# Nine reordering edits in a two-stage mixture kernel: ScalarE copies, one tile load, router steps, the opening and one adapter product

## The chip, the cores and the metric

The kernel runs on one core of a Trainium2 chip. The metric is the device time of one execution in microseconds, as the median of several executions. Engines are named PE (TensorE), ACT (ScalarE), DVE (VectorE), POOL (GpSimd) and SP (SyncE, whose queue issues most DMAs).

## What is computed

The input x holds 2048 tokens of 1024 features in fp32 (8 rows of 256; one adapter index per row). A gated feed-forward layer with low-rank adapters comes first, then a router with eight experts, of which each token takes two; the result is added to x.

```python
def lora_add(base, inp, A, B):                     # A, B chosen per row by itok
    t = einsum('bri,bni->bnr', Ab, inp)
    return base + einsum('bor,bnr->bno', Bb, t) * 0.5
gate = lora_add(x @ W_gate.T, x, A_gate, B_gate)   # 1024 -> 2752
up   = lora_add(x @ W_up.T,   x, A_up,   B_up)
y    = lora_add((silu(gate) * up) @ W_down.T, silu(gate) * up, A_down, B_down)
logits = y @ W_g + b_g                             # 8 experts
top2   = top_k(logits, 2)
out = x + mean over top2 of relu(y @ W_e + b_e)
```

## The kernel before, in words

Every fp32 operand is split into a high and a low part, and a product is three matmuls (high by high, high by low, low by high; lines 1840 to 1842, in mm3). Splitting is the work of the other engines: ACT copies the high part (w_hi, a_hi, d_hi, b_hi, x_hi), DVE or POOL subtracts it to get the low part (w_lo, a_lo, b_lo, x_lo on DVE, d_lo on POOL). Weight matrices are multiplied by a Strassen-like scheme of seven products, which need sums of weight blocks (mix_w on POOL) and of x blocks (x0_t1 to x0_t4 on DVE, in the opening).

The tokens go in two groups g of 1024. For each group the gate/up stage runs 21 pairs q of column blocks. Pair q has seven products j of twelve 512-column matmuls (product), in the PSUM banks bk to bk+3 (bk is 0 or 4). The adapters enter as lora1_out: two 256-column matmuls each (line 1886), added into a bank that a product has filled. ACT copies banks to SBUF (e_copy, k = 0 to 3), which releases the next product into the same bank (semaphore s_ec); DVE adds the copies and the banks (c_add), then silu and gated make the activations, which go to a scratch area in HBM (act_store). The last pair, q = 20, and a half unit end the stage. The adapter factors of two pairs (number p) come by a gather on POOL's queue (gather_b), are split by b_hi (ACT, line 1135) and b_lo (DVE, line 1140), for w = 0 and 1 and t = 0 and 1.

In the down stage the activations are loaded back (load_a, one tile per piece, FT<-act_scratch), split by a_hi (ACT, line 973) and a_lo (DVE, line 977), and multiplied by the down weights (d_hi, d_lo) in 39 pieces m, in seven stages of five pieces, with four short remainder pieces (rem). At the end of a stage DVE adds PSUM banks to SBUF tiles (d_add, line 1324), and the next stage's matmuls into these banks wait for it.

The router's logits are dot products on DVE against a broadcast row of the router weights. A step is one instruction with an accumulator (l_step, line 1381; 64 steps o per group, four per loaded row; l_step1, line 1394, 64 steps k on the eight y tiles of the first group's second half, while group 1's gate/up stage runs). load_wb and load_wb1 fetch the weight rows, load_y fetches y tile t for l_step1 steps 8t to 8t+7. l_sum and choice then add the halves and the bias and pick two experts. The expert stage follows: tokens are grouped by expert and multiplied in blocks.

The order of each engine's work is written by hand: every step is added to its engine's list with a key, a position on PE's axis of products (op(g, n): n = 0 to 148 are gate/up products, op_m(g, m) the pieces of the down stage, two units apart; early(us) turns a time in the opening into a key), and each list is sorted by key. An engine takes its steps strictly in that order, and each step waits for the semaphores that its operands need. SP's list issues the loads and stores in the same way.

What the change touches: the keys of constants(False) on SP (the tables of indices that adapter_rows and adapter_rows2 read on DVE to make the gather lists), of adapter_rows2 and x0_t1 (DVE, opening), of b_hi and b_lo (before: `op(g, 14 * p) - 1.6` for t = 0, w = 0), of a_hi for the first two tiles of a group's down stage and d_hi for its first weight piece, of l_step (l_key), of load_y, and the place of one lora1_out with the c_add that reads its bank.

Of the kernel before, what the change touches and what calls it, by code (L numbers as in the profile page):

```python
# [103 lines left out]
def op(g, n):  # L104
    return g * OPS + n
# [37 lines left out]
def build(nc, xp, xn, wp, agu, bgu, bdn, itok, wgt, wgb, bg, we, be, cst_f, cst_i, ident_d, ut_d, out):  # L143
# [6 lines left out]
    with ctx:  # L150
# [177 lines left out]
        def pe_op(g, n):  # L328
            return g * OPS + n + 1
# [296 lines left out]
        sp.add(-40, load_w0, 0, 0)  # L626
        for k in range(4):
            sp.add(-39 + k, load_b11, k)
        sp.add(-35.5, constants, False)
        sp.add(-35, load_w0, 1, 0)  # L630
        sp.add(-34, load_w0, 0, 1)
        for j, (o, h) in enumerate([(2, 0), (2, 1), (1, 0), (1, 1), (3, 0), (3, 1)]):
# [58 lines left out]
        def l_key(g, o):  # L691

            if o < 32:
                m = 10 + o // 2
            else:
                m = 26 + sum(o - 32 >= n for n in (2, 6, 10, 14, 18, 22, 26, 30))
            return op_m(g, m) + 2.3 + 0.001 * o

        for g in range(NG):
# [2 lines left out]
        def l1_key(k):  # L702
            return op(1, 12.6 + 2 * k)

        for k in range(64):
            sp.add(l1_key(k - 2) + 1.2, load_wb1, k)
            if k % 8 == 0:
                sp.add(l1_key(k - 1) + 0.5, load_y, k // 8)
        for n in range(17):
            sp.add(op(1, 16.3 + 7 * n), copy_x, n)  # L710

# [489 lines left out]

        def c_add(e, g, q, k):
            bk = 4 * (q % 2)
            e.wait_ge(s_pe, pe_op(g, pos(g, q, [4 if q < 2 else 1, 6, 6, 6][k])))
            e.wait_ge(s_ec, ec_of(g, 4 * q + [1, 3, 4, 2][k]))
            if q == 0 and k == 0:
                e.wait_ge(s_yst, 16 * 2)
                e.wait_ge(s_xl, 30)
            if q == 1 and k == 0:
                if g:  # L1210
                    e.wait_ge(s_yst, 16 * 4)
                else:
                    e.wait_ge(s_c, 4)
                    e.wait_ge(s_xl, 16)
                    e.wait_ge(s_xp, 4)
            if (q % 2 and q > 1 and k == 0) or (q == 20 and k == 2):
                e.wait_ge(s_st, 16 * 7 * (g * 10 + q // 2))
            if q % 2 == 0 and q:
                e.wait_ge(s_mu, g * 44 + 4 * (q // 2))
            e.tensor_tensor(c_tile(q, k), tile(E_T + [0, 2, 0, 1][k]), PS[:, bk + [1, 2, 3, 0][k], :],  # L1220
                            ALU.add).then_inc(s_c, 1)
# [220 lines left out]
        for g in range(NG):  # L1442
# [9 lines left out]
                act.add(key, w_hi, g, n)  # L1452
                dve.add(op(1, -1.88 + 0.01 * n) if g and n < 4 else key + 0.13, w_lo, g, n)
            for m in range(NM):
                act.add(op_m(g, m) - 3.97, d_hi, g, m)
            for jj in range(35):
                key = op_m(g, FIRST_M[jj // 5] + jj % 5) - 3.95
                if jj < 3:
                    key = op(g, [144.2, 144.3, 149.4][jj])
                act.add(key, a_hi, g * 35 + jj)  # L1460
                dve.add(key + 0.2, a_lo, g * 35 + jj)
            for k in range(4):
# [19 lines left out]
            for p in range(11):  # L1482
                for t in range(2):
                    for w in range(2):
                        if p == 0:
                            key = op(g, [2.9, 5.9][w]) if g else early([34.0, 39.0][w])
                        else:
                            key = op(g, 14 * p) + [[-1.6, 4.3], [0.1, 4.3]][t][w]
                        act.add(key + 0.01 * t, b_hi, g, p, t, w)
                        dve.add(key + 0.01 * t + 0.005, b_lo, g, p, t, w)  # L1490
            for i in range(4):
# [11 lines left out]
            for q in range(NP):  # L1503
                for k in range(4):
                    if (g, q) == (0, 0):
                        act.add(early(48.9 if k == 0 else 52.5 + 0.1 * k), plain_silu, k)
                        continue
                    key = 9.2 if g and q == 1 and k == 0 else when_at(g, q, [0, 2, 3, 5][k]) + 1.05
                    act.add(op(g, key), e_copy, g, q, k)
                    due = op(g, when_at(g, q, [4 if q < 2 else 1, 6, 6, 6][k]) + [1.1, 1.05, 1.1, 1.15][k])  # L1510
                    dve.add(due, c_add, g, q, k)
                    if q % 2 == 0 and (q < 20 or k < 2):
                        act.add(due + (1.6 if q < 20 else 0.35), silu, g, q, k)
                    if q % 2:
                        dve.add(due + 0.3, gated, g, q, k)
                    elif q == 20 and k >= 2:
                        dve.add(due + 0.3, gated, g, q, k - 2)
# [27 lines left out]
        dve.add(stage_end(1, 6) + 1.21, l_add, 2)  # L1545
        dve.add(stage_end(1, 6) + 1.22, choice, 3)
        for h in range(2):
            dve.add(early(15.1 + 0.1 * h), x0_t1, h)
            dve.add(early(29.0 + 0.1 * h), x0_t2, h)
            dve.add(early(37.0 + 0.1 * h), x0_t3, h)  # L1550
            dve.add(early(37.5 + 0.1 * h), x0_t4, h)
# [123 lines left out]
                                   op0=ALU.mult, op1=ALU.add).then_inc(s_idx, 1)  # L1675

        dve.add(early(7.5), adapter_rows)
        dve.add(early(14.9), adapter_rows2)

        EP = PS[:, 1, 0:4]  # L1680
        RKV = PS[:, 7, 0:136].rearrange("p (t e) -> p t e", e=8)
# [155 lines left out]
        def _(e):  # L1837
# [52 lines left out]
            def product(g, q, j):  # L1890

                bk = 4 * (q % 2)
                ec = ec_of(g, 4 * q)
                n = pos(g, q, j)
                e.wait_ge(s_lo, lo_of(g, n))
                if j == 0:
                    if q >= 2:
                        e.wait_ge(s_c, g * 85 + 4 * (q - 1))
                    elif g:
                        if q:  # L1900
                            e.wait_ge(s_ev, 28 * g)
                        else:
                            e.wait_ge(s_ev, ev_of(g - 1, 5, 3))
                    m = main1(g, n, "B11", bk, True, True)
                elif j == 1:
                    m = main1(g, n, "B21", bk + 1, True)
                    if q >= 2:
                        m = lora1_out(g, q, 0, 0, bk + 1)
                elif j == 2:
                    if q == 1:  # L1910
                        e.wait_ge(s_t1l, 4 * g + 2)
                    m = main1(g, n, "T1", bk + 2, True, True)
                elif j == 3:
                    e.wait_ge(s_ec, ec + 1)
                    m = main1(g, n, "T2", bk, False, True)
                elif j == 4:
                    e.wait_ge(s_ec, ec + 2)
                    m = main1(g, n, "B22", bk + 2, False)
                    if q < 2:
                        m = lora1_out(g, q, 0, 0, bk + 1)  # L1920
                elif j == 5:
                    e.wait_ge(s_ec, ec + 3)
                    m = main1(g, n, "T3", bk, False, True)
                else:
                    if q == 1:
                        e.wait_ge(s_t1l, 4 * g + 4)
                    main1(g, n, "T4", bk + 3, True)
                    lora1_out(g, q, 0, 1, bk + 2)
                    e.wait_ge(s_ec, ec + 4)
                    lora1_out(g, q, 1, 1, bk)  # L1930
                    m = lora1_out(g, q, 1, 0, bk + 3)
                m.then_inc(s_pe, 4 if (g, n) == (0, 10) else 1)
# [433 lines left out]
```

## Time and profile before

| | |
|---|---|
| median of 3 runs | 1832.73 us (1832.62 to 1834.29) |
| the profiled execution | 1832.88 us, its span 1831.1 us |
| granted TensorE clock | 0.998 over the span |
| PE busy | 1809.7 us (99%), 8588 matmuls |
| DVE / ACT / POOL busy | 1247.5 (68%) / 754.1 (41%) / 1090.9 us (60%) |
| group 0: gate/up to 444, down stage to 691 | |
| group 1: gate/up to 1124, down stage to 1361 | |
| expert stage | 1390 to 1831, PE busy 429.8 us |

The rows below are lines of views of this profiled execution. A line of the timeline gives the start in us from the span's beginning, the duration in us, engine, line of the kernel, operation, tile written and read with their shapes, the number of instructions joined in it, and in brackets the idle time of that engine just before it with what ended it. The ends of matmuls are modelled: a 512-column matmul is shown as 0.39 us though the next may start 0.23 after it.

### The profile page before, as it was taken

The page shows a single profiled execution, that of the slowest core. Times are in us where ns is not written, and L with a number is a line of the kernel's source. Part 1 is how long each engine was busy: PE and PEld are TensorE (multiplying, and loading weights), DVE is VectorE, ACT ScalarE, POOL GpSimd, SP SyncE. Part 2 cuts the span into 40 slices and gives each one's busy share as a digit, 9 for nine tenths or more (in the row PEclk, how much of TensorE's full clock was granted, in tenths as well). Part 3 has the DMA queues.
Part 4 walks back from the last instruction along what each step waited for, and adds up shares of the span by engine and source line. Part 5 has one row for each costly group of instructions (what it writes and reads, how often), then busy time and mean ns, then how long its engine had stood idle before and what let it go on. Part 6 is the DMA issues. An engine that isn't in the chain of part 4 may idle for free. (4 is left out here: it accounts for less than half of the span.)

```text
span 1831.1 us, 25229 instructions
## 1 busy us (share of the span) xinstructions
PE 1809.7 (99%) x8588; PEld 1505.7 (82%) x8588; DVE 1247.5 (68%) x1491; ACT 754.1 (41%) x1197; POOL 1090.9 (60%) x712
## 2 busy tenths in 40 slices
PE   9999999999999999999999999999999999999997
PEld 7788888888888888888888888888888888888886
DVE  8978888875567897888888886477788743234400
ACT  6544444344543336444434444443323333333332
POOL 2788888873434454556655543444434777777764
PEclk9999999999999999999999999999999999999999
DMA  6566667645577655555666655576636875667643
GB/s 232 171 235 216 207 213 237 233 135 178 177 248 245 226 177 180 180 179 181 201 204 206 202 185 191 193 261 220 220 110 194 245 193 150 146 186 196 150 104 48
DMA packets 128973, 350.34 MB, mean 191 GB/s; under 512 B 15296, under 2 KB 17216, under 8 KB 128576
## 3 DMA queue, kind: packets, MB, share of 16 engines
q1 hardware_dynamic: 110896, 286.94, 46.0%
q0 software_dynamic: 17952, 61.75, 14.0%
q8 instruction: 77, 1.26, 0.3%
q14 instruction: 48, 0.39, 0.1%
HBM read 267.49 MB, written 90.05 MB: 195 GB/s over the span
## 5 line engine op out<-in xcount | busy, mean ns | idle before, releaser
L1840 PE MATMUL PS<-R,ring 128*128 128x512 f32 (+1 forms) x1804 | 707.9, 392 | 3.9 <-DVE R L1023 1.2
L1841 PE MATMUL PS<-R,ring 128*128 128x512 f32 (+1 forms) x1804 | 703.0, 390 | 0.0
L1842 PE MATMUL PS<-R,ring 128*128 128x512 f32 (+1 forms) x1804 | 702.5, 389 | 0.0
L1840 PEld LDWEIGHTS PS<-R,ring 128*128 128x128 f32 x1804 | 339.0, 188 | 73.3 <-issue 4.3
L1842 PEld LDWEIGHTS PS<-R,ring 128*128 128x128 f32 x1804 | 338.7, 188 | 71.6
L1841 PEld LDWEIGHTS PS<-R,ring 128*128 128x128 f32 x1804 | 339.2, 188 | 65.7
L825 POOL TENSOR_TENSOR ring<-raw,ring 128x1024 fp32r<-128x1024 f32 x78 | 192.5, 2468 | 268.5 <-ACT ring L964 268.4
L1840 PE MATMUL PS<-ring,R 128*128 128x512 f32 x592 | 231.7, 391 | 1.7 <-DVE FT L1324 1.7
L1841 PE MATMUL PS<-ring,R 128*128 128x512 f32 x592 | 230.9, 390 | 0.0
L1842 PE MATMUL PS<-ring,R 128*128 128x512 f32 x592 | 230.4, 389 | 0.0
L804 POOL DMA_INDIRECT brw<-in_bgu,idx_b x88 | 95.1, 1080 | 225.7 <-DVE R L1140 189.2
L977 DVE TENSOR_TENSOR R<-FT,R 128x1024 fp32r<-128x1024 f32 x70 | 156.7, 2241 | 89.6 <-ACT R L973 89.3
L957 DVE TENSOR_TENSOR ring<-FT,ring 128x512 fp32r<-128x512 f32 x164 | 169.9, 1046 | 56.8 <-ACT ring L953 55.6
L1832 DVE CAST R<-raw 128x1024 fp32r<-128x1024 f32 x56 | 67.6, 1207 | 183.2 <-PE PS L1842 162.6
L953 ACT ACTIVATE ring<-FT 128x512 fp32r<-128x512 f32 x164 | 103.1, 631 | 211.7 <-PE PS L1842 120.5
L964 ACT ACTIVATE ring<-raw 128x1024 fp32r<-128x1024 f32 x78 | 82.7, 1060 | 247.4 <-PE PS L1842 175.2
L957 DVE TENSOR_TENSOR ring<-raw,ring 128x512 fp32r<-128x512 f32 x131 | 157.4, 1209 | 16.9 <-ACT ring L953 16.5
L953 ACT ACTIVATE ring<-raw 128x512 fp32r<-128x512 f32 x131 | 82.3, 631 | 189.6 <-PE PS L1842 144.2
L891 POOL TENSOR_TENSOR ring<-ytp,ring 128x512 fp32r<-128x512 f32 x72 | 103.9, 1520 | 71.2 <-ACT ring L1576 71.2
L1840 PEld LDWEIGHTS PS<-ring,R 128*128 128x128 f32 x592 | 111.2, 188 | 25.3 <-DVE FT L1324 2.5
L1842 PEld LDWEIGHTS PS<-ring,R 128*128 128x128 f32 x592 | 111.1, 188 | 23.7
L1220 DVE TENSOR_TENSOR FT<-FT,PS 128x512 f32<-128x512 f32 x164 | 107.9, 679 | 30.9 <-PE PS L1886 30.1
(196 smaller groups left out, 2393.5 us busy)
## 6 DMA issues: line engine op xcount, KB each, us to landing
raw<-in_wp SPq DMA_DIRECT2D x122, 512.0 KB
act_scratch<-FT SPq DMA_DIRECT2D x140, 256.0 KB, 5.0
FT<-act_scratch SPq DMA_DIRECT2D x70, 512.0 KB, 4.0
raw<-in_we SPq DMA_DIRECT2D x64, 512.0 KB
ytp<-in_wgb SPq DMA_DIRECT2D x96, 256.0 KB, 4.7
raw<-wt_scratch SPq DMA_DIRECT2D x40, 512.0 KB
out<-in_xn SPq DMA_DIRECT2D x17, 512.0 KB, 5.6
y_scratch<-FT SPq DMA_DIRECT2D x7, 1024.0 KB, 6.1
```

Of the source, the lines that this page charges most:

```text
L804: e.indirect_dma_start(out=brw[0:96, j * 512:(j + 1) * 512], out_offset=None, in_=bgu.rearrange("(r a) n -> r (a n)", a=2), in_offset=ioa( ...
L825: e.tensor_tensor(slot2(n, 1), pair(raw_t(i)), slot2(n, 0), ALU.subtract).then_inc(s_lp, 1)
L891: e.tensor_tensor(ring_t(b % 2, 1)[:, c], ytp[:, c], ring_t(b % 2, 0)[:, c], ALU.subtract).then_inc(s_tlo if n else s_tl0, 1)
L953: e.activation(slot(op(g, n), 0), w_src(g, n), ACT.Copy).then_inc(s_hi, 4 if (g, n) == (0, 10) else 1)
L957: e.tensor_tensor(slot(op(g, n), 1), w_src(g, n), slot(op(g, n), 0), ALU.subtract).then_inc(s_lo, 4 if (g, n) == (0, 10) else 1)
L964: e.activation(slot2(n, 0), pair(raw_t(i)), ACT.Copy).then_inc(s_hi, 2)
L977: e.tensor_tensor(a_ring(j, 1), raw_a(j), a_ring(j, 0), ALU.subtract).then_inc(s_al, 1)
L1220: e.tensor_tensor(c_tile(q, k), tile(E_T + [0, 2, 0, 1][k]), PS[:, bk + [1, 2, 3, 0][k], :], ALU.add).then_inc(s_c, 1)
L1832: link(e.tensor_copy(s_w_t(ex, k, 0), raw_t(i)))
L1840: e.matmul(out_, hi, whi, start=start, stop=False, skip_group_check=True)
L1841: e.matmul(out_, hi, wlo, start=False, stop=False, skip_group_check=True)
L1842: return e.matmul(out_, lo, whi, start=False, stop=stop, skip_group_check=True)
```

## The change

SP: the two small tables are issued behind one more weight load; load_y is moved 0.15 of a product ahead. DVE: adapter_rows2 and x0_t1 change places in the opening; the logits' steps of the first 32 come at 2.5 per piece instead of 2, and in the second 32 none at piece 31, and 5, 5, 4 at pieces 32, 33, 34. ACT: b_hi for t = 0, w = 0 goes behind the bank copy e_copy(q, 3) of the pair before; a_hi of the first two tiles goes behind the last adapter factors, and d_hi of the first piece behind e_copy(20, 3). PE: in pair 0 of group 1 the adapter part of bank bk+1 (called C11) moves from behind product j = 4 to behind j = 5, and its c_add waits for that.

```diff
--- before.py
+++ after.py
@@ -626,7 +626,7 @@
         sp.add(-40, load_w0, 0, 0)
         for k in range(4):
             sp.add(-39 + k, load_b11, k)
-        sp.add(-35.5, constants, False)
+        sp.add(-34.5, constants, False)
         sp.add(-35, load_w0, 1, 0)
         sp.add(-34, load_w0, 0, 1)
         for j, (o, h) in enumerate([(2, 0), (2, 1), (1, 0), (1, 1), (3, 0), (3, 1)]):
@@ -691,9 +691,9 @@
         def l_key(g, o):
 
             if o < 32:
-                m = 10 + o // 2
-            else:
-                m = 26 + sum(o - 32 >= n for n in (2, 6, 10, 14, 18, 22, 26, 30))
+                m = 10 + 2 * o // 5
+            else:
+                m = 26 + sum(o - 32 >= n for n in (2, 6, 10, 14, 18, 18, 23, 28))
             return op_m(g, m) + 2.3 + 0.001 * o
 
         for g in range(NG):
@@ -705,7 +705,7 @@
         for k in range(64):
             sp.add(l1_key(k - 2) + 1.2, load_wb1, k)
             if k % 8 == 0:
-                sp.add(l1_key(k - 1) + 0.5, load_y, k // 8)
+                sp.add(l1_key(k - 1) + 0.35, load_y, k // 8)
         for n in range(17):
             sp.add(op(1, 16.3 + 7 * n), copy_x, n)
 
@@ -1201,7 +1201,7 @@
 
         def c_add(e, g, q, k):
             bk = 4 * (q % 2)
-            e.wait_ge(s_pe, pe_op(g, pos(g, q, [4 if q < 2 else 1, 6, 6, 6][k])))
+            e.wait_ge(s_pe, pe_op(g, pos(g, q, [(5 if q == 0 else 4) if q < 2 else 1, 6, 6, 6][k])))
             e.wait_ge(s_ec, ec_of(g, 4 * q + [1, 3, 4, 2][k]))
             if q == 0 and k == 0:
                 e.wait_ge(s_yst, 16 * 2)
@@ -1452,11 +1452,11 @@
                 act.add(key, w_hi, g, n)
                 dve.add(op(1, -1.88 + 0.01 * n) if g and n < 4 else key + 0.13, w_lo, g, n)
             for m in range(NM):
-                act.add(op_m(g, m) - 3.97, d_hi, g, m)
+                act.add(op_m(g, m) - (3.97 if m else 3.9), d_hi, g, m)
             for jj in range(35):
                 key = op_m(g, FIRST_M[jj // 5] + jj % 5) - 3.95
                 if jj < 3:
-                    key = op(g, [144.2, 144.3, 149.4][jj])
+                    key = op(g, [145.2, 145.3, 149.4][jj])
                 act.add(key, a_hi, g * 35 + jj)
                 dve.add(key + 0.2, a_lo, g * 35 + jj)
             for k in range(4):
@@ -1485,7 +1485,7 @@
                         if p == 0:
                             key = op(g, [2.9, 5.9][w]) if g else early([34.0, 39.0][w])
                         else:
-                            key = op(g, 14 * p) + [[-1.6, 4.3], [0.1, 4.3]][t][w]
+                            key = op(g, 14 * p) + [[-0.93, 4.3], [0.1, 4.3]][t][w]
                         act.add(key + 0.01 * t, b_hi, g, p, t, w)
                         dve.add(key + 0.01 * t + 0.005, b_lo, g, p, t, w)
             for i in range(4):
@@ -1507,7 +1507,7 @@
                         continue
                     key = 9.2 if g and q == 1 and k == 0 else when_at(g, q, [0, 2, 3, 5][k]) + 1.05
                     act.add(op(g, key), e_copy, g, q, k)
-                    due = op(g, when_at(g, q, [4 if q < 2 else 1, 6, 6, 6][k]) + [1.1, 1.05, 1.1, 1.15][k])
+                    due = op(g, when_at(g, q, [(5 if q == 0 else 4) if q < 2 else 1, 6, 6, 6][k]) + [1.1, 1.05, 1.1, 1.15][k])
                     dve.add(due, c_add, g, q, k)
                     if q % 2 == 0 and (q < 20 or k < 2):
                         act.add(due + (1.6 if q < 20 else 0.35), silu, g, q, k)
@@ -1545,7 +1545,7 @@
         dve.add(stage_end(1, 6) + 1.21, l_add, 2)
         dve.add(stage_end(1, 6) + 1.22, choice, 3)
         for h in range(2):
-            dve.add(early(15.1 + 0.1 * h), x0_t1, h)
+            dve.add(early([14.0, 15.1][h]), x0_t1, h)
             dve.add(early(29.0 + 0.1 * h), x0_t2, h)
             dve.add(early(37.0 + 0.1 * h), x0_t3, h)
             dve.add(early(37.5 + 0.1 * h), x0_t4, h)
@@ -1675,7 +1675,7 @@
                                    op0=ALU.mult, op1=ALU.add).then_inc(s_idx, 1)
 
         dve.add(early(7.5), adapter_rows)
-        dve.add(early(14.9), adapter_rows2)
+        dve.add(early(13.4), adapter_rows2)
 
         EP = PS[:, 1, 0:4]
         RKV = PS[:, 7, 0:136].rearrange("p (t e) -> p t e", e=8)
@@ -1916,11 +1916,13 @@
                 elif j == 4:
                     e.wait_ge(s_ec, ec + 2)
                     m = main1(g, n, "B22", bk + 2, False)
-                    if q < 2:
+                    if q < 2 and (g, q) != (1, 0):
                         m = lora1_out(g, q, 0, 0, bk + 1)
                 elif j == 5:
                     e.wait_ge(s_ec, ec + 3)
                     m = main1(g, n, "T3", bk, False, True)
+                    if (g, q) == (1, 0):
+                        m = lora1_out(g, q, 0, 0, bk + 1)
                 else:
                     if q == 1:
                         e.wait_ge(s_t1l, 4 * g + 4)
```

## Rows read from the trace of the kernel before

**Rows 1.** PE's waits by line waited for: us in total, times, longest.
```profile
PE PS L1840 <- DVE FT L1324: 1.7, 2, 0.8
PE PS L1886 <- ACT FT L1195: 1.5, 2, 0.7
PE PS L1886 <- DVE R L1140: 1.4, 2, 1.1
```

**Rows 2.** Timeline of the opening, ACT and DVE (start, us, engine, line, operation).
```profile
8.42 0.17 DVE L1661 CAST loraf<-lorai 128x8 f32<-128x8 int32 x1
...
8.93 1.27 ACT L953 ACTIVATE ring<-raw 128x512 fp32r<-128x512 f32 x2 [1.15 <-DMA raw<-in_wp]
...
10.84 1.06 ACT L1007 ACTIVATE R<-FT 128x1024 fp32r<-128x1024 f32 x1 [0.64 <-DMA FT<-in_xp]
...
23.55 1.23 DVE L1011 TENSOR_TENSOR R<-FT,R 128x1024 fp32r<-128x1024 f32 x1 [0.27 <-ACT R L1007]
```

**Rows 3.** Timeline at three groups of six adapter matmuls (PE) and one ACT copy.
```profile
301.33 1.05 PE L1886 MATMUL PS<-R 96*128 96x256 f32 x6
...
340.46 0.63 ACT L1135 ACTIVATE R<-brw 96x512 fp32r<-96x512 f32 x1 [3.40 <-DMA brw<-in_bgu,idx_b]
...
341.61 1.28 PE L1886 MATMUL PS<-R 96*128 96x256 f32 x6
...
940.54 0.88 PE L1886 MATMUL PS<-R 96*128 96x256 f32 x6
```

**Rows 4.** Timeline at the end of gate/up: PE in group 0, PE and ACT in group 1.
```profile
442.31 0.50 PE L1886 MATMUL PS<-R 96*128 96x256 f32 x2
...
444.12 0.40 PE L1840 MATMUL PS<-R,ring 128*128 128x512 f32 x1
...
1119.18 1.06 ACT L973 ACTIVATE R<-FT 128x1024 fp32r<-128x1024 f32 x1 [4.53 <-DMA FT<-act_scratch]
...
1120.79 0.39 PE L1842 MATMUL PS<-R,ring 128*128 128x512 f32 x1
...
1123.34 0.40 PE L1840 MATMUL PS<-R,ring 128*128 128x512 f32 x1
```

**Rows 5.** Down stage, group 0: timeline of DVE, POOL and PE; last, DVE busy, 529 to 556.6.
```profile
657.29 3.23 DVE L1381 CUSTOM_DVE_ANT_0 FT<-FT,ytp 128x512 f32<-128x512 f32 x1
...
661.19 0.50 PE L1840 MATMUL PS<-ring,R 128*128 128x512 f32 x1 [0.83 <-DVE FT L1324]
...
680.89 1.30 POOL L739 TENSOR_TENSOR FT<-raw 128x512 f32<-128x512 f32 x1 [3.49 <-DMA raw<-in_wp]
...
682.30 1.29 DVE L1363 TENSOR_TENSOR msk<-oh 128x32 bf16<-128x32 bf16 x1
...
683.51 2.47 DVE L1324 TENSOR_TENSOR FT<-FT,PS 128x512 f32<-128x512 f32 x4
...
684.76 0.39 PE L1840 MATMUL PS<-ring,R 128*128 128x512 f32 x1
...
529.00:556.60 27.60, 22.52 (x32) 1.00 0.87 298
```

**Rows 6.** Timeline of pair 0 of group 1, ACT and PE.
```profile
718.10 0.60 ACT L1195 ACTIVATE FT<-PS 128x512 f32<-128x512 f32 x1
...
718.41 0.40 PE L1886 MATMUL PS<-R 96*128 96x256 f32 x2
```

**Rows 7.** Timeline around the load of y tile 4: DVE, SP's queue, PE.
```profile
919.43 0.69 DVE L1394 CUSTOM_DVE_ANT_0 FT<-FT,ytp 128x512 f32<-128x512 f32 x1
...
921.74 0.58 SPq L600 DMA_DIRECT2D FT<-y_scratch  x1
...
926.43 0.69 DVE L1394 CUSTOM_DVE_ANT_0 FT<-FT,ytp 128x512 f32<-128x512 f32 x1 [4.00 <-DMA FT<-y_scratch]
...
928.36 0.39 PE L1842 MATMUL PS<-R,ring 128*128 128x512 f32 x1
...
935.10 0.39 PE L1840 MATMUL PS<-R,ring 128*128 128x512 f32 x1
```

## The prediction

> **What bounds the kernel now.** I read the shares of busy time first: TensorE (PE) 1809.7 of 1831.1 us, 99%. Only the gaps in PE's stream can be won, some 20 us in all, and each edit is worth the gap it closes, if what came next on PE isn't late too. So the second view is PE's waits [rows 1]: short waits, mostly twice each, once per token group. The listed releasers cover VectorE (DVE) adds, ScalarE (ACT) copies and DVE's low halves of adapter factors. The third view is the timeline around each gap. Two paces turn gaps into prices. A 512-column matmul starts every 0.227 us: its row says 0.39, but the next starts 0.227 later, as the starts of any unstalled product show. An adapter matmul (256 columns) takes 0.12: six in a row end, start to start, after 0.72, though their row at 940.54 says 0.88 [rows 3]. A broken stream costs more than its listed idle, since the time to the next start counts. The granted clock is 0.998 over the run, the 2.4 GHz level, so no term for the clock stands in the sum.
>
> From 1390 us on, the expert stage runs on PE without waits. Whatever is gained before arrives at the end in full, and PE's order makes each gain add to the others.
>
> **The opening (constants, adapter_rows2, x0_t1).** The two small tables are issued behind one more 512 KB weight load. Before, they had landed by 8.42, where DVE's cast reads them; that weight load was released at 8.93 [rows 2]. So the index rows come 0 to 0.5 us later (8.93 less 8.42), and behind them the gathers that use them, the ACT and DVE work on what is gathered, and PE's wait on DVE's adapter factors, of 1.1 us [rows 1], the third line. The weights come earlier, but PE then stands before the next product anyway, which waits for the x tile that landed at 10.84 [rows 2]. The new order of the DVE pieces gains nothing: the DVE row at 23.55 shows idle time in front, waiting for ACT, so its earlier work was not the limit. I take the middle: **-0.25** (-0.5 to 0).
>
> **ACT copies ahead of adapter factors (b_hi, b_lo).** ACT waits 3.40 us for the gathered factor at 340.46 and only then frees the bank copy that PE's last adapter matmuls need. Six of them take 1.28 there and 1.05 at 301.33, against 0.88 unstalled [rows 3]: 0.17 and 0.40, and the starts behind them say 0.18 and 0.39. With the copy first, both go: **+0.55** (0.4 to 0.57). Moved along is b_lo on DVE; its reader is the adapter matmul one product and more later, about 8 us, which covers it; without that cover the 0.55 would be lost again.
>
> **ACT copies ahead of the act loads (a_hi 0 and 1, d_hi 0).** At the end of gate/up ACT waits for the reload of the activations: 4.53 us until 1119.18 in group 1. Behind a_hi stand the adapter factors and the bank copies. PE's last two plain matmuls and six adapter matmuls take from 1120.79 to 1123.34, 2.55, where 0.23 + 0.72 = 0.95 is due: 1.6. In group 0 from 442.31 to 444.12, 1.81 for 0.72: 1.09 [rows 4]. The factors' copies now stand ahead of both a_hi, and the last bank copy ahead of d_hi, but still behind a_hi. In group 1 it ends at 1119.18 + 1.06 + 0.60 = 1120.84, and its reader, after one plain and two adapter matmuls, is due at 1120.79 + 0.23 + 0.24 = 1121.26: 0.4 to spare, if the load lands where it does; group 0 has more. I take both waits as gone, **+2.7**; the low end, for a load that is later, keeps about half of each, 1.5. d_hi is 0.6 later, far ahead of its first reader in the down stage; without that room it would cost the 0.6.
>
> **Logits' steps (l_key).** Each step is a DVE instruction of 0.68, 0.61 start to start. The new keys put two or three of them behind each of the first pieces, none behind piece 31, and 5, 5, 4 behind 32 to 34. So the four that stand ahead of the adds of stage 5 go; the last of them took 3.23 instead of 0.68, since GpSimd (POOL) was at work beside it (657.29) [rows 5]. PE waits for those adds at 661.19 and once in group 1, the two of 1.7 us together in the first line of [rows 1]. The idle of 0.83 at 661.19 counts from a modelled end, so start to start the wait costs 0.83 + 0.39 - 0.23 = 0.99, and the first matmul behind it takes 0.50 instead of 0.39, 0.11 more [rows 5]. Group 1: nothing late follows (the later add is reached with room): **+1.1** (1.0 to 1.1). Group 0: behind the gain stands the next wait. The last stage's first matmul of its remainder starts at 684.76 and needs the add that starts at 683.51 and takes 0.68 (four make 2.47) [rows 5]: done at 684.19, 0.57 in advance. DVE in front of it is filled with the steps that were moved back and with the logits' sum and choice, so it comes forward by 0 to 0.5 only, while PE would come by 1.1. The mixing of weights on POOL (1.30 an instruction, four in a row from 680.89, released by a load that PE's progress frees) comes forward with PE and lies then beside the sum's and choice's small adds. One such add at 682.30 took 1.29, about the whole POOL instruction, where 0.19 would do. Gain 1.1, one more such catch 1.2: **-0.1** (+1.1 with no catch, -1.3 with two).
>
> These rows agree with a rule that speaks against the change: the Trainium skill, "SBUF — State Buffer", section "Who interferes with whom", says that VectorE and GpSimd share a port pair as an exclusive lock and that a VectorE instruction with two SBUF inputs contends with a GpSimd one that reads SBUF. By it every catch would last until POOL's instruction ends, and the term of group 0 would lie at its low end if both small adds began inside one.
>
> **The y tile (load_y).** SP's queue held the y load for t=4 behind an activation store. It was issued at 921.74; its last reader had started at 919.43 and taken 0.69, so 920.2 was possible. DVE waited for it until 926.43 (4.00), late by more than PE's room: from 928.36 to 935.10 PE has 25 matmuls, 5.68 at pace, and took 6.74 [rows 7]. Coming 1.5 us earlier covers the 1.06: **+1.0** (0.7 to 1.05). The load passes only that store here; the stores wait some 1.5 us longer, and their tiles are written again about 9 us later. Without that room DVE's add there would be late by the same 1.5.
>
> **C11 (adapter part in j=5).** ACT's bank copy at 718.10 + 0.60 = 718.70 releases product j=5. The two adapter matmuls at 718.41 filled that wait [rows 6]; now they stand behind it, 2 x 0.12: **-0.25** (to 0, if the copy comes earlier with the factors' other order). The add that waits for this product comes one product later, with room.
>
> **The sum.** -0.25 + 0.55 + 2.7 + 1.1 - 0.1 + 1.0 - 0.25 = 4.75 us. From the profiled execution's own 1832.88 that gives 1828.13; the median of the runs is 0.15 below it, so **1828.0**. All low ends: -0.5 + 0.4 + 1.5 + 1.0 - 1.3 + 0.7 - 0.25 = 1.55, 1831.2. All high ends: 0.57 + 2.7 + 1.1 + 1.1 + 1.05 = 6.5, 1826.2.
>
> **Rivals.**
> (1) Full collision in group 0: both small adds are caught by the mixing, which lowers that term by 1.2, to -1.3, and the sum to 3.55: 1829.2. For it: 682.30. Against: the sum's adds are short and may slip between two POOL instructions.
> (2) The second act load is late: the bank copy behind a_hi finds its 0.4 us used up, half of each wait returns, -1.2, and with the opening's worst another -0.25: a sum of 3.3 to 3.55, 1829.2 to 1829.4. With (1) besides, 1830.6. For it: ACT's waits of about 4 us for these loads [rows 4].
> (3) No collision: group 0 gives 1.1 too: 1826.8.
> (4) Slower, one mechanism: DVE's debt in the first half of the down stage. Six steps more by piece 22 are 6 x 0.61 = 3.7 us; between 529 and 556.6 DVE was busy 22.52 of 27.60 [rows 5], 5.1 idle. Each added step caught by POOL costs 3.23 - 0.68 = 2.55 more. From one caught step on (6.2 against 5.1) the next low halves of the activations are late for PE; with two caught it is 3.7 in each group: 4.75 - 7.4 = -2.7, 1835.4, and from there on slower than before; with three it is 6.2 in each group, -7.7, 1840.4. Against: the idle time shows that three steps fit, and POOL's conversions there already catch the activations' low halves instead.
> (5) The reordering does not do what it says: a wait of the same length reappears behind each moved copy, because the transfers land when they did. Then 1832.5.
>
> **How the numbers follow.** Forecast (1827 to 1829.2) 0.55; (1) 0.13; (2) 0.14; (3) 0.09; (4) 0.05; (5) 0.04. About 0.2% (3.7 us, so 1829.06) is what a measurement of this kernel can tell from no change. Faster by more: most of the forecast and (3), 0.61. Slower by more: (4) with three caught, 0.04. Same: 0.35. The range goes from 1826.0 to 1831.0, the bounds of the sum rounded outward; it leaves out (4) and (5).
>
> **What would show it.** Each gap above in the new trace: adapter matmuls at 0.12 apart near 301, 341, 443 and 1122; no PE wait on DVE adds near 661 and 1340; 25 matmuls in 5.7 near 930; the wait before j=5 longer by 0.24; the cast of the tables at 8.4 to 8.9. Wrong would be: ACT still waiting for act loads ahead of the last bank copy, DVE's sum and choice each over 1 us near 680, or new PE waits on low halves between 530 and 660.

## The result, and the profile after

The changed kernel takes 1829.13 us (median of 13 runs, 1827.06 to 1831.19); the kernel before, on the same chips, 1833.80 (13 runs, 1832.62 to 1836.09). The ratio is 0.9972, 95% interval 0.9964 to 0.998: 4.7 us less by the medians, 3.7 to 6.6 by the interval. The forecast was 4.75 less; its 1828.0 lies 1.1 lower than the measured time since the kernel before took 1832.73 in the three runs then at hand. The sum met the difference, but several of its terms missed in directions that cancel, and only the runs behind it show which.

The profiled execution of the changed kernel took 1828.97 us, its span 1827.2. First PE's waits (engine and line waited for, us in total, times, longest), which answer to [rows 1]:

```profile
PE PS L2176 <- DVE FT L1653: 1.5, 1, 1.5
PE PS L1840 <- DVE ring L957: 1.4, 1, 1.4
PE PS L1840 <- DVE FT L1324: 1.3, 2, 0.9
PE PS L1840 <- issue: 1.1, 2, 1.0
PE PS L1886 <- DVE R L1140: 0.9, 1, 0.9
...
PE PS L1840 <- ACT FT L1195: 0.3, 1, 0.3
```

The two waits of adapter matmuls on ACT's bank copies (1.5 us) are gone, and one of the two on DVE's factors. The line "L1840 <- DVE FT L1324", PE waiting for d_add, is still there twice with 1.3 us. The two of before, near 661 and 1340, are gone as forecast; these are two others, as the timeline shows. The moves of ACT work came out as planned. At the end of gate/up, in group 0 and in group 1, the six adapter matmuls now run in one piece (answers to [rows 4]):

```profile
439.38 1.06 ACT L973 ACTIVATE R<-FT 128x1024 fp32r<-128x1024 f32 x1 [2.98 <-DMA FT<-act_scratch]
440.35 0.58 ACT L1195 ACTIVATE FT<-PS 128x512 f32<-128x512 f32 x1
...
441.78 0.88 PE L1886 MATMUL PS<-R 96*128 96x256 f32 x6
442.50 0.40 PE L1840 MATMUL PS<-R,ring 128*128 128x512 f32 x1
...
1118.48 1.06 ACT L973 ACTIVATE R<-FT 128x1024 fp32r<-128x1024 f32 x1 [3.71 <-DMA FT<-act_scratch]
1119.44 0.58 ACT L1195 ACTIVATE FT<-PS 128x512 f32<-128x512 f32 x1
...
1120.14 0.88 PE L1886 MATMUL PS<-R 96*128 96x256 f32 x6
1120.86 0.40 PE L1840 MATMUL PS<-R,ring 128*128 128x512 f32 x1
```

The bank copy ends at 1120.02. The row of six starts at 1120.14, and the matmuls in it that need the bank which the copy frees come 0.24 later, at 1120.38. So 0.36 us is left there, against the 0.4 of the forecast.

The y tile (answers to [rows 7]):

```profile
919.22 1.68 DVE L1394 CUSTOM_DVE_ANT_0 FT<-FT,ytp 128x512 f32<-128x512 f32 x1
...
920.98 0.33 SPq L600 DMA_DIRECT2D FT<-y_scratch  x1
...
924.06 1.19 DVE L1394 CUSTOM_DVE_ANT_0 FT<-FT,ytp 128x512 f32<-128x512 f32 x1 [1.95 <-DMA FT<-y_scratch]
```

The load is issued right behind its last reader, which happened to take 1.68 here, and lands at 924.06 instead of 926.43; no PE wait is left between 927 and 935.

Now the new wait. DVE, POOL and PE at the adds of stage 2 in group 0:

```profile
552.70 0.68 DVE L1381 CUSTOM_DVE_ANT_0 FT<-FT,ytp 128x512 f32<-128x512 f32 x1
553.25 2.41 POOL L825 TENSOR_TENSOR ring<-raw,ring 128x1024 fp32r<-128x1024 f32 x1 [2.16 <-ACT ring L964]
...
553.31 2.90 DVE L1381 CUSTOM_DVE_ANT_0 FT<-FT,ytp 128x512 f32<-128x512 f32 x1
...
556.14 2.47 DVE L1324 TENSOR_TENSOR FT<-FT,PS 128x512 f32<-128x512 f32 x4
...
556.87 0.50 PE L1840 MATMUL PS<-ring,R 128*128 128x512 f32 x1 [0.90 <-DVE FT L1324]
```

The third step behind this piece starts 0.06 us after POOL's d_lo and ends 0.55 us after it, at 556.21: it is caught, which from here on means that a DVE instruction lasts until a POOL instruction beside it has ended. At its usual 0.68 it would have ended at 553.99, and the adds would have been 2.2 us earlier. It is the step that the new keys put there. Another third step had been caught 11 us before:

```profile
542.26 2.51 POOL L825 TENSOR_TENSOR ring<-raw,ring 128x1024 fp32r<-128x1024 f32 x1 [2.06 <-ACT ring L964]
...
542.43 2.89 DVE L1381 CUSTOM_DVE_ANT_0 FT<-FT,ytp 128x512 f32<-128x512 f32 x1
...
545.26 1.22 DVE L977 TENSOR_TENSOR R<-FT,R 128x1024 fp32r<-128x1024 f32 x1
...
548.75 3.41 DVE L977 TENSOR_TENSOR R<-FT,R 128x1024 fp32r<-128x1024 f32 x1
```

In the kernel before, DVE had idle time ahead of the same two a_lo:

```profile
544.79 2.59 DVE L977 TENSOR_TENSOR R<-FT,R 128x1024 fp32r<-128x1024 f32 x1 [1.15 <-ACT R L973]
...
550.23 2.85 DVE L977 TENSOR_TENSOR R<-FT,R 128x1024 fp32r<-128x1024 f32 x1 [0.49 <-ACT R L973]
```

So the added steps and the first catch used up the idle time in front of a_lo, and the second catch stood behind all of it, right ahead of the adds. In group 1 of this execution two steps were caught as well (1220.94 and 1226.65, 2.89 and 2.87 us), but not one behind the last a_lo, and PE did not wait.

The second d_add wait is in the last stage of group 0, where [rows 5] had 0.57 us of room:

```profile
679.67 0.19 DVE L1407 TENSOR_TENSOR Lg<-Lg,bg_s 128x32 f32<-128x32 f32 x1
...
681.40 1.28 POOL L742 TENSOR_TENSOR FT<-FT,raw 128x512 f32<-128x512 f32 x1
681.44 1.28 DVE L1363 TENSOR_TENSOR msk<-oh 128x32 bf16<-128x32 bf16 x1
...
682.64 1.87 DVE L1324 TENSOR_TENSOR FT<-FT,PS 128x512 f32<-128x512 f32 x3
...
683.46 0.47 PE L1840 MATMUL PS<-ring,R 128*128 128x512 f32 x1 [0.43 <-DVE FT L1324]
```

As before, one small add of the choice is caught, and none of the sum's. The third place is product j=5 of pair 0 in group 1, where C11 was moved (answers to [rows 6]):

```profile
715.92 1.15 ACT L1135 ACTIVATE R<-brw 96x512 fp32r<-96x512 f32 x2 [1.56 <-DMA brw<-in_bgu,idx_b]
...
717.62 0.60 ACT L1195 ACTIVATE FT<-PS 128x512 f32<-128x512 f32 x1
...
718.31 0.47 PE L1840 MATMUL PS<-R,ring 128*128 128x512 f32 x1 [0.95 <-issue]
```

ACT stands 1.56 us for gathered factors, then makes the copy that j=5 needs. It is the arrangement that the change removes in later pairs (b_hi ahead of a bank copy), left in place for this one.

To see stretches of all runs together, I took the start of the same matmul (by its number in PE's order) in each profiled execution, and how far it lies from the same matmul in the execution of [rows 1 to 7]. The table gives what each stretch adds to that difference, in us; minus is faster. The stretches end at the times given for the kernel before. Their cuts lie in unstalled parts, so that each holds one term of the sum.

```
stretch (ends at)      factors  end gu0  stage2  stage5/6  rem g0  j=5    y      end gu1  stage2  stage5/6
                       352      449      565 g0  681 g0    690     723    937    1129     1241 g1 1363 g1
changed                -0.58    -1.13     1.17   -1.41      0.65    1.01  -1.07  -1.60     0.00   -1.45
changed again          -1.13    -1.13     0.00   -1.41      0.56    0.51  -1.07  -1.60     1.38   -1.44
  two steps per piece  -0.59    -1.13     0.00   -1.41      0.76    0.63  -1.07  -1.60     0.00   -1.45
  copy first           -0.61    -1.13     0.00   -1.41      0.50   -0.21  -1.07  -1.60     1.22   -1.44
  both                 -0.56    -1.13     0.00   -1.41      0.62   -0.21  -1.07  -1.60     0.00   -1.45
  C11 back             -0.57    -1.13     0.00   -1.41      0.66    0.65  -1.07  -1.60     1.19   -1.45
  three steps          -0.56    -1.13     1.73   -1.41      0.60    0.95  -1.07  -1.60     1.70   -1.45
  both, sum late       -0.58    -1.13     0.00   -1.41     -0.02   -0.21  -1.07  -1.60     0.00   -1.45
  and C11 back         -0.57    -1.13     0.00   -1.41     -0.02   -0.21  -1.07  -1.60     0.00   -1.45
before, + act loads    -0.35    -1.13     0.00   -0.01     -0.02    0.70   0.44  -1.60     0.00   -0.05
before, + logits       -0.43    -0.05     1.76   -1.41      0.56    0.58   0.25  -0.37     1.28   -1.45
before, + y tile       -0.30    -0.03     0.00   -0.02      0.00    0.49  -1.07  -0.71     0.00   -0.04
before, + factors      -0.56    -0.02     0.00    0.02      0.00    0.46   1.14  -0.29     0.00   -0.03
```

Left out are the opening (to 54), which lies anywhere from -0.73 to 1.06, a place near 1080, where adapter matmuls wait for DVE's factors in some executions (0 to 0.75), 0.13 near 940 in one execution, and the expert stage (within 0.2 of nothing). The first column runs from 54 to 352 and holds two things more than the waits of [rows 3]: in "changed again" -0.53 near 75, where PE did not stand before a bank copy as in the others, and in "before, + y tile" 0.3 near 181. Most entries agree to 0.1 us between executions; those that don't are waits on a race of two engines or on a transfer.

The kernel before is one execution too. The runs that lack an edit show the same waits longer or shorter than it does: near 1122 by up to 0.71, before j=5 and at the y tile by up to 0.70 and 1.14. So an entry is the worth of an edit against that one execution, and not against a usual one.

### The profile page after: what moved, and what is told of

Same layout as the page of the kernel before. It is cut to its first block, busy times and chain, and to the rows that moved or that the text cites. A ratio compares the mean times of both kernels' runs of the same rounds, so it can differ in the third digit from the quotient of the medians.

```text
span 1827.2 us, 25229 instructions
## 1 busy us (share of the span) xinstructions
PE 1807.6 (99%) x8588; PEld 1506.0 (82%) x8588; DVE 1253.7 (69%) x1491; ACT 754.6 (41%) x1197; POOL 1091.6 (60%) x712
## 4 chain that ended last, share of the span: by engine, by line
PE 88%; DVE 5%; issue 3%; DMA 2%; POOL 1%; ACT 1%; SPq 0%; DVEq 0%; POOLq 0%; ACTq 0%
PE PS L1840 27%; PE PS L1841 27%; PE PS L1842 27%; PE PS L1886 2%; PE PS L1969 2%; PE PS L2203 2%; DVE R L977 1%; DVE ring L957 1%; DVE FT L1381 1%; PE PS L1873 0%; DMA FT<-y_scratch 0%; DMA raw<-wt_scratch 0%; DVE FT L1244 0%; DVE FT L1324 0%; DVE FT L1394 0%
## 5 line engine op out<-in xcount | busy, mean ns | idle before, releaser
L1840 PE MATMUL PS<-R,ring 128*128 128x512 f32 (+1 forms) x1804 | 707.6, 392 | 4.4 <-DVE ring L957 1.4
L1840 PEld LDWEIGHTS PS<-R,ring 128*128 128x128 f32 x1804 | 339.2, 188 | 73.5 <-issue 4.3
L1840 PE MATMUL PS<-ring,R 128*128 128x512 f32 x592 | 231.4, 391 | 1.3 <-DVE FT L1324 1.3
L957 DVE TENSOR_TENSOR ring<-raw,ring 128x512 fp32r<-128x512 f32 x131 | 165.2, 1269 | 12.3 <-ACT ring L953 11.8
L1840 PEld LDWEIGHTS PS<-ring,R 128*128 128x128 f32 x592 | 111.1, 188 | 24.4 <-DVE FT L1324 1.3
L1842 PEld LDWEIGHTS PS<-ring,R 128*128 128x128 f32 x592 | 111.1, 188 | 23.4
L1841 PEld LDWEIGHTS PS<-ring,R 128*128 128x128 f32 x592 | 111.2, 188 | 21.6
```

The source lines that it names most:

```text
L957: e.tensor_tensor(slot(op(g, n), 1), w_src(g, n), slot(op(g, n), 0), ALU.subtract).then_inc(s_lo, 4 if (g, n) == (0, 10) else 1)
L1840: e.matmul(out_, hi, whi, start=start, stop=False, skip_group_check=True)
L1841: e.matmul(out_, hi, wlo, start=False, stop=False, skip_group_check=True)
L1842: return e.matmul(out_, lo, whi, start=False, stop=stop, skip_group_check=True)
```

## The experiments

All runs were timed beside the kernel before. Ratios are against it, with 95% intervals.

**The changed kernel once more**, no edit.

> The changed kernel unedited, as the base of the runs beside it. Theory A: the new PE wait near 557 (0.90 us, on the adds of stage 2) comes from one logits step that starts within 0.1 us of POOL's d_lo and is caught in most executions: 0.5 to 1.0 us of wait again at that place, and another wait of about 1.0 before product j=5 near 718. Rival B: it is a steady lack of DVE time: the wait is there in both groups (near 557 and near 1232). Time 1829 us, 4 to 5.5 below the kernel before.

1828.85 us, ratio 0.9972 (0.9961 to 0.9982). The wait near 557 is gone in this execution, and the same wait stands in group 1:

```profile
1228.81 2.65 POOL L825 TENSOR_TENSOR ring<-raw,ring 128x1024 fp32r<-128x1024 f32 x1 [2.52 <-ACT ring L964]
...
1229.12 2.88 DVE L1381 CUSTOM_DVE_ANT_0 FT<-FT,ytp 128x512 f32<-128x512 f32 x1
...
1231.94 2.47 DVE L1324 TENSOR_TENSOR FT<-FT,PS 128x512 f32<-128x512 f32 x4
...
1232.67 0.50 PE L1840 MATMUL PS<-ring,R 128*128 128x512 f32 x1 [1.04 <-DVE FT L1324]
```

The wait before j=5 is shorter than 1 us here (0.51 in the table, against 1.01). So neither expectation held as written: the catch is neither always near 557 nor in both groups. In group 0 the step behind the last a_lo now started 0.10 us ahead of POOL's d_lo, and it was POOL that took longer (2.86 instead of 2.41):

```profile
552.51 0.68 DVE L1381 CUSTOM_DVE_ANT_0 FT<-FT,ytp 128x512 f32<-128x512 f32 x1
...
552.61 2.86 POOL L825 TENSOR_TENSOR ring<-raw,ring 128x1024 fp32r<-128x1024 f32 x1 [2.33 <-ACT ring L964]
```

Over the five executions with the new keys of the first half (table) PE waits at these adds in one group in four of them, and in both in one.

**Two steps per piece in the first half.**

```diff
-                m = 10 + 2 * o // 5
+                m = 10 + o // 2
```

> The changed kernel, with the first 32 logits steps back at two per piece. Both theories: the wait near 557 is gone (1.09 us). Theory A (what is won in group 0 is swallowed before product j=5 near 718, where ACT's bank copy stands behind the gathered factors): the time falls by less than half of that, 0 to 0.5 us, and the wait before j=5 grows. Rival B (gains before that point add to the end, and the gap near 718 is only the moved adapter part): the time falls by 1.0 to 1.1 us.

1827.56 us, ratio 0.9965 (0.9951 to 0.9979), 1.3 us below the changed kernel beside it. The stretches of stage 2 are at 0.00 in both groups. Theory A of that text, that group 0's gain would be swallowed before j=5, fell: that stretch is 0.63 here, as in the unedited runs, not larger, so what is won before it passes through. The two timed medians alone do not tell 1.3 from 0.5; the table does.

**The bank copy first.**

```diff
-                            key = op(g, [2.9, 5.9][w]) if g else early([34.0, 39.0][w])
+                            key = op(g, [2.9, 6.06][w]) if g else early([34.0, 39.0][w])
```

> The changed kernel, with b_hi of pair 0, w=1 in group 1 moved behind the bank copy e_copy(1,0,2) (key 5.9 to 6.06). Theory A: the wait of 0.95 us before product j=5 near 718 goes, and the time falls by 0.6 to 1.2 us (there are 0.57 us of room at the next bank copy, near 727). Rival B (the wait is due to the moved adapter part, not to the gather): the wait stays and the time is the same within 0.3 us.

1828.09 us, ratio 0.9967 (0.9955 to 0.9979). ACT now makes the copy before it turns to the factors, and PE runs on:

```profile
714.05 0.60 ACT L1195 ACTIVATE FT<-PS 128x512 f32<-128x512 f32 x1
714.54 1.14 ACT L1135 ACTIVATE R<-brw 96x512 fp32r<-96x512 f32 x2
...
715.63 0.39 PE L1842 MATMUL PS<-R,ring 128*128 128x512 f32 x1
715.85 0.39 PE L1840 MATMUL PS<-R,ring 128*128 128x512 f32 x1
```

The stretch falls from 0.51 and 1.01 in the two executions of the changed kernel to -0.21, by 0.7 to 1.2 us. C11 stays where the change put it, so the wait is shown to come from the factors ahead of the copy, and not from C11.

**Both edits.**

> The changed kernel with both edits: two steps per piece in the first half, and the bank copy ahead of the gathered factors. Theory A: now the gain at 557 passes the place near 718: 1.5 to 2.3 us faster than the changed kernel. Rival B: the first edit alone, 1.0 to 1.1 us.

1825.81 us, ratio 0.9953 (0.994 to 0.9967), 3.0 below the changed kernel beside it. The two gains add; the rest of the 3.0 is within the spread of the opening.

**The parts of the change one by one, each on the kernel before.** The edits are those of the diff ahead of the prediction: a_hi and d_hi; l_key; load_y; the key of b_hi. The edits of the opening were not run alone.

> The kernel before, with only the moves of a_hi 0 and 1 and d_hi 0. My sum: 2.7 us faster, the waits at the last bank copies gone in both groups (1.1 near 443, 1.4 to 1.6 near 1122). Rival: what is won in group 0 is lost again at the adds of the last stage (684) or before product j=5 near 718, so only group 1's 1.4 arrives.

1831.64 us, ratio 0.9984 (0.9975 to 0.9993): 3.1 by the medians. The table has 1.13 and 1.60, 2.73 together. The adds of the last stage take nothing back (-0.01 and -0.02). Before j=5 this execution lost 0.70, where the two below without a gain in group 0 lost 0.49 and 0.46, so at most 0.2 of group 0's 1.13 can have gone there. The rival fell.

> The kernel before, with only the new places of the logits' steps. My sum: 1.1 in group 1 and -0.1 net in group 0, 1.0 us faster. Rival, from the runs before this one: a step behind pieces 10 to 16 is caught by POOL ahead of the adds of stage 2 in one group of the two, 1.1 us lost, while the adds of stage 5 give 1.1 to 1.5 in each: 0.5 to 1.5 us faster, with a wait of about 0.9 near 557 or near 1235 that the kernel before does not have.

1833.29 us, ratio 0.9988 (0.9979 to 0.9997): 1.4 less by the medians. Both sides of the rival's account are there: the adds of stage 5 and the short wait behind give 1.41 and 1.45, and stage 2 loses 1.76 and 1.28, in both groups in this execution. The remainder of group 0 takes 0.56 back. By these stretches the edit cost this execution 0.7, while the medians show a gain: the 11 runs lie from 1829.76 to 1835.34, and how many of them were caught in no group, in one or in both is not known.

> The kernel before, with only load_y ahead of the activation store. My sum: 1.0 us faster, all of it between 928 and 935. Rival (the load waits for its last reader anyway, or the stores behind it are late): no change, within 0.3 us, or a wait about 9 us later.

1832.76 us, ratio 0.9992 (0.9983 to 1.0001); the table has 1.07 in that stretch and no wait 9 us later. Without this edit the stretch lay at 0 to 1.14 (four executions with the old key, the kernel before's own being the best of them), with it at -1.07 each time.

> The kernel before, with only the adapter factors of t=0, w=0 behind the bank copy. My sum: 0.55 us faster, 0.18 near 301 and 0.39 near 341, nothing in group 1. Rival: DVE's low halves of the factors, moved with them, become late for the adapter matmuls in group 1, where the logits' steps now stand ahead of them: 0.3 us or more lost there, no gain in sum.

1834.86 us, ratio 0.9998 (0.9989 to 1.0007): no gain can be measured. The stretch is -0.56, against -0.30 to -0.43 in the three runs on the kernel before that lack the edit: 0.1 to 0.3 us. In those the wait for gathered factors was shorter at 301 and 341, or lay elsewhere. With the y tile's edit alone the six matmuls near 301 and 341 run in 0.88, and those near 181 are late:

```profile
179.58 0.63 ACT L1135 ACTIVATE R<-brw 96x512 fp32r<-96x512 f32 x1 [3.32 <-DMA brw<-in_bgu,idx_b]
...
180.81 1.20 PE L1886 MATMUL PS<-R 96*128 96x256 f32 x6
```

With the edit no execution shows such a wait near 181, 301 or 341. So it does what it is for, but the execution of [rows 3] had more of these waits than the others.

**C11 back behind j=4**, on the changed kernel.

```diff
-                    if q < 2 and (g, q) != (1, 0):
+                    if q < 2:
...
-                    if (g, q) == (1, 0):
-                        m = lora1_out(g, q, 0, 0, bk + 1)
```

> The changed kernel, with the adapter part C11 and its c_add back behind product j=4. My sum: 0.25 us faster than the changed kernel, as the two adapter matmuls fill the wait for the bank copy again: between 700 and 722 PE loses 0.24 less. Rival: the copy's landing, which differs from run to run by 0.5 us in the unedited kernels, hides it: no difference beyond that.

1827.72 us, ratio 0.9964 (0.995 to 0.9978). The stretch is 0.65; with C11 moved it is 0.51 to 1.01. A price of 0.24 can be neither shown nor excluded so.

**Three steps per piece**, on the changed kernel: the suspected cause made larger.

```diff
-                m = 10 + 2 * o // 5
+                m = 10 + o // 3
```

> The changed kernel, with three logits steps behind each of the first pieces instead of two or three. Theory A (a step caught by POOL ahead of the adds of stage 2, by the extra steps in front of them): the wait at these adds comes in both groups, 1.2 to 1.8 us each, 1.2 to 2.5 us slower than the changed kernel. Rival (the catch is luck of start times, not of the number of steps): as the changed kernel, one wait of 1.2 in one group.

1831.13 us, ratio 0.9982 (0.9973 to 0.9992). Both groups are caught, 1.73 and 1.70; in group 1:

```profile
1232.47 2.40 POOL L825 TENSOR_TENSOR ring<-raw,ring 128x1024 fp32r<-128x1024 f32 x1 [2.16 <-ACT ring L964]
1232.54 2.88 DVE L1381 CUSTOM_DVE_ANT_0 FT<-FT,ytp 128x512 f32<-128x512 f32 x1
...
1236.69 0.50 PE L1840 MATMUL PS<-ring,R 128*128 128x512 f32 x1 [1.41 <-DVE FT L1324]
```

With two steps per piece, in eight executions (the kernel before's among them), PE waits at the adds of stage 2 in no group of sixteen; with two or three, in six of ten; with three, in two of two. Single steps are caught with two per piece as well (1218.08 and 1223.78 in group 1 of the run with two steps per piece, 2.88 and 2.87 us), but not right ahead of the adds. The number of steps in front of the adds is the cause, and the start times decide within it.

**The sum and the choice late**, beside the two edits above.

```diff
-            dve.add(op_m(g, 34) + 2.38, l_sum, 2 * g)
-            dve.add(op_m(g, 34) + 2.39, choice, 2 * g)
+            dve.add(op_m(g, 34) + 2.38 if g else op(1, 1.5), l_sum, 2 * g)
+            dve.add(op_m(g, 34) + 2.39 if g else op(1, 1.51), choice, 2 * g)
```

> The changed kernel with two steps per piece in the first half, the bank copy ahead of the gathered factors, and the logits' sum and choice of group 0 moved from ahead of the adds of stage 6 to behind the last w_lo before the first t1_lo of group 1, where DVE is idle for 3.1 us. If the choice's add that is caught by POOL's mixing (1.29 instead of 0.19) is what makes PE wait 0.5 us near 683: the 0.5 to 0.65 us between 681 and 690 go, 0.5 us faster than with the two edits alone (about 1825.3). Rival: DVE's steps of logits alone hold the adds back, or what is won there is lost before j=5: same time.

1826.36 us, ratio 0.9953 (0.9939 to 0.9967). The remainder of group 0 goes from 0.62 to -0.02, and j=5 gives none of it back:

```profile
679.14 0.68 DVE L1324 TENSOR_TENSOR FT<-FT,PS 128x512 f32<-128x512 f32 x1
679.76 1.29 POOL L739 TENSOR_TENSOR FT<-raw 128x512 f32<-128x512 f32 x1 [4.08 <-DMA raw<-in_wp]
680.15 0.69 DVE L1324 TENSOR_TENSOR FT<-FT,PS 128x512 f32<-128x512 f32 x1 [0.34 <-PE PS L1842]
...
697.01 1.98 DVE L1360 TENSOR_TENSOR oh<-cf,mi 128x64 bf16<-128x64 f32 x1
699.03 0.17 DVE L1363 TENSOR_TENSOR msk<-oh 128x32 bf16<-128x32 bf16 x1
```

The adds, which read PSUM, run in 0.69 beside POOL's mixing, and the catch (1.98 for the comparison) now lies where it delays nothing that PE waits for. The time is not 0.5 below that of the two edits alone (1825.81): the opening of this execution stood at 1.06, against -0.24 there. The stretch shows the gain, the medians of five runs do not.

> The same three edits and C11 back behind j=4. With the bank copy early nothing waits before j=5, so the place of the two adapter matmuls makes no difference: same as the run beside it within 0.2 us. Rival: the moved adapter part has a cost of its own, 0.25 us.

1825.82 us (1825.11 to 1826.01), ratio 0.995 (0.9936 to 0.9964). No stretch of the table differs from the run beside it, so the place of C11 has no price once the copy is early. This version is 8.7 us below the kernel before by the medians, and below the changed kernel, whose ratio lies at 0.9972, by some 3 to 4.

## Why the forecast came out, and which steps missed

**The logits' steps** are the step that failed, in three terms that nearly cancel. First, stage 2: "The new keys put two or three of them behind each of the first pieces" stood there without a price, and the cover was named only under rival (4): the idle time of DVE. That idle time lies ahead of a_lo, waiting for ACT, and not ahead of the adds, so it did not protect them. The price is 1.2 to 1.8 us in one group of an execution, sometimes in both. Rival (4) had the mechanism, added steps caught by POOL until the idle time is used up. It put the late work at the low halves of the activations, where it was the adds, and priced two catches at 3.7 us in each group. Two catches cost 1.2 in group 0 of the profiled execution and nothing in its group 1: what counts is whether a step between the last a_lo and the adds is caught.

Second, group 0 at the last stage. The forecast's "one more such catch 1.2" did not come: the choice was caught once, as before. That the add "comes forward by 0 to 0.5 only" held to a tenth. The add came from 683.51 to 682.64, 0.87, but 0.45 of that was already won at 565; over the eight executions with the new keys of the second half and the sum in its old place, this stage's own part is 0.35 to 0.58. So PE, which gained 1.41, lost 0.6 of it again at these adds: 0.8 instead of -0.1.

Third, PE had lost some 0.27 at the matmul behind a_lo(34) in both groups, and that wait went too; the forecast left it out. So group 1 gave 1.45 instead of 1.1. Together: 0.8 + 1.45 - 1.25 (one group caught) = 1.0, what the forecast had with 1.1 - 0.1. That these cancel is luck.

**The act loads** (+2.7) were right in mechanism, and in size against the execution that they were read from: 1.13 + 1.60 = 2.73. Rival (2) did not occur. In group 1 that execution had waited longest: three others with the old order lay at -0.37, -0.71 and -0.29, which leaves 0.9 to 1.3 of the 1.60, and 2.4 on the average for both groups.

**The y tile** (+1.0) was right in mechanism: 1.07 against its own execution, 1.5 against the mean of the four with the old key, the others of which had lost more there. The time of issue was not 920.2 but 920.98, since the last reader took 1.68; it was still early enough.

**The factors** (+0.55) were mis-sized: 0.3 against the mean of the four executions without the edit. The two waits were priced from the one execution that had both. Nothing became late behind b_lo near 301 and 341: it ran at 301.12, and the matmuls went through in 0.88.

**The opening** (-0.25) cannot be told. Its stretch lies between -0.42 and 0.69 in five executions with the old order and between -0.73 and 1.06 in nine with the new, so nothing of that size is to be seen. The table cast ran at 8.48 instead of 8.42, so the 0 to 0.5 of delay was 0.06 there.

**C11** (-0.25): not shown. The stretch before j=5 lies at 0.51 to 1.01 with C11 moved (mean 0.78 of four) and at 0 to 0.70 without (0.48 of six), so a price of 0.25 is possible and lies within the spread. What the forecast did not see is that the whole wait before j=5 was there to be won by the change's own means, the copy first.

Against the means of the executions that lack each edit the sum is 0.3 (factors) + 2.4 (act loads) + 0.8 + 1.4 - 1.25 (logits) + 1.5 (y tile) - 0.3 (before j=5) = 4.85, against 4.7 measured by the medians. The opening is left out, and it moves by more than the difference, so that the two lie so close proves little; the signs and sizes of the terms come from the stretches.

**The shared port.** The Trainium skill, "SBUF — State Buffer", section "Who interferes with whom", says that the port pair which VectorE and GpSimd share is an exclusive lock, that issue order decides who blocks, and that a VectorE instruction with at most one SBUF input, outside the two-port modes, does not contend. The traces agree: the step of 553.31 ended 0.55 us after the d_lo that began 0.06 before it, about its own 0.61; in the changed kernel once more the step of 552.51 began 0.10 before the d_lo, and the d_lo took 2.86 instead of 2.41; and the add of 680.15, with one input in PSUM, took 0.69 beside POOL. The records' start times alone do not order every catch: the comparison of 697.01 began 0.59 before POOL's mixing at 697.60 and still ended 0.09 after it; by the record, a gather instruction of POOL was running until 697.58.

## What to carry to other kernels

Where a step is moved on a busy engine, price its new place as carefully as the old one: count what stands between it and the next instruction that the bounding engine waits for, and whether an instruction of POOL can start just before it and catch it. Idle time of an engine protects only what is queued behind that idle time. A wait read from one execution is the size of that execution: before a forecast is split into terms of a few tenths, see how far such terms move between executions of the same kernel; a difference of the same instruction's start in two traces, stretch by stretch, tells parts of 0.2 us that medians of ten runs don't.

## What the runs showed that was not expected

The same kernel loses 1.2 to 1.4 us in group 0 in one execution and in group 1 in another, and not by anything in its order: in group 0 POOL's d_lo starts 0.06 us ahead of the step in the one and 0.10 behind it in the other. The opening alone moves by up to 1.8 us between executions (-0.73 to 1.06), where the 13 timed runs of the changed kernel spread over 4.1; the remaining stretches, outside the few named waits, repeat to 0.1 us.
